# A row-recurrent convolution on one core: chain 1 starts 2 steps behind chain 0 instead of 23

**Profiler page.** The page is one execution under the profiler, slowest core; times in us unless marked ns, Lnnn a source line. Parts: engine busy times, 40 slices in busy tenths (PEclk is TensorE's granted clock), DMA queues, the critical chain, the costliest instruction groups (busy, mean ns, idle before and its releaser), DMA issues.

```text
span 2126.3 us, 31771 instructions
## 1 busy us (share of the span) xinstructions
PE 2019.9 (95%) x10066; PEld 1696.4 (80%) x10066; DVE 1875.2 (88%) x3864; ACT 1651.0 (78%) x3080; POOL 554.2 (26%) x341
## 2 busy tenths in 40 slices
PE   2888899999999999999999999999999999999998
PEld 0788777888888888888888888888888888888997
DVE  7888788988889888989888989998888999998997
ACT  6999988788888888588888888778887665654553
POOL 0122122222222222222222222222222222223222
PEclk7999999999999999999999999999999999999999
DMA  9576645465556656356555755445563342332322
GB/s 380 187 253 216 189 134 190 139 200 177 166 165 218 186 182 213 108 158 206 186 169 160 235 170 190 151 128 186 174 196 119 132 147 93 117 117 94 117 94 70
DMA packets 218565, 356.53 MB, mean 168 GB/s; under 512 B 5280, under 2 KB 201888, under 8 KB 218400
## 3 DMA queue, kind: packets, MB, share of 16 engines
q1 hardware_dynamic: 218400, 354.51, 51.6%
HBM read 236.52 MB, written 117.96 MB: 167 GB/s over the span
## 4 chain that ended last, share of the span: by engine, by line
PE 71%; ACT 14%; DVE 10%; issue 4%; DMA 0%; DVEq 0%; POOLq 0%; POOL 0%; ACTq 0%
PE y_ps L395 41%; PE one_ps L395 16%; PE minus_ps L395 14%; ACT xn L501 7%; ACT unused L558 4%; DVE z L745 3%; DVE e L755 2%; ACT unused L549 1%; DVE z L757 1%; ACT positive L529 1%; DVE e L768 1%; ACT positive L526 0%; DVE bn L643 0%; DVE ends L775 0%; DVE middle L761 0%
## 5 line engine op out<-in xcount | busy, mean ns | idle before, releaser
L385 POOL TENSOR_TENSOR xr<-positive,xr 128x800 f32<-128x800 f32 (+1 forms) x334 | 552.8, 1655 | 1565.8 <-DVE middle L761 1203.1
L395 PE MATMUL y_ps<-ends,w 128*128 128x264 f32 (+1 forms) x4008 | 803.2, 355 | 14.4 <-DVE ends L775 13.8
L395 PEld LDWEIGHTS y_ps<-ends,w 128*128 128x128 f32 x4008 | 671.2, 188 | 126.2 <-issue 24.3
L501 ACT ACTIVATE xn<-xr,norm 128x102 f32<-128x102 f32 x1528 | 766.1, 582 | 1.4 <-DVE norm L704 1.4
L395 PE MATMUL y_ps<-e,w 128*128 128x272 f32 (+1 forms) x2004 | 459.8, 365 | 42.1 <-DVE e L755 25.0
L395 PE MATMUL one_ps<-middle,w 128*128 128x272 f32 (+1 forms) x2004 | 458.1, 364 | 0.0
L395 PE MATMUL minus_ps<-middle,w 128*128 128x272 f32 (+1 forms) x2004 | 451.4, 361 | 0.0
L395 PEld LDWEIGHTS y_ps<-e,w 128*128 128x128 f32 x2004 | 342.0, 189 | 120.6 <-DVE e L755 53.2
L745 DVE SCALAR_TENSOR_TENSOR z<-y_ps,xn 128x864 f32<-128x864 f32 (+1 forms) x326 | 303.0, 930 | 127.5 <-PE y_ps L395 74.8
L395 PEld LDWEIGHTS one_ps<-middle,w 128*128 128x128 f32 x2004 | 342.7, 189 | 67.3 <-DVE middle L761 8.6
L395 PEld LDWEIGHTS minus_ps<-middle,w 128*128 128x128 f32 x2004 | 345.6, 189 | 58.3
(11 more groups left out here) (66 smaller groups left out, 682.3 us busy)
## 6 DMA issues: line engine op xcount, KB each, us to landing
xr<-in_x SPq DMA_DIRECT2D x96, 1200.0 KB, 9.1
out<-xr SPq DMA_DIRECT2D x96, 1200.0 KB, 7.7
stat_in<-in_x SPq DMA_DIRECT2D x124, 900.0 KB, 5.6
xr<-in_x SPq DMA_DIRECT2D x4, 900.0 KB, 10.8
xr<-in_taps SPq DMA_DIRECT2D x1, 576.0 KB, 13.5
bias_col<-in_bias SPq DMA_DIRECT2D x1, 0.5 KB, 14.2
```

Source lines behind the costliest of these rows:

```text
L385: nc.gpsimd.tensor_tensor(x_row(c, n, lo, hi), positive[lane][:, lo:hi, :], x_row(c, n, lo, hi), ALU.add).then_inc(row_final[lane], 1)
L395: return nc.tensor.matmul(bank, weight, moving, start=start, stop=stop, skip_group_check=True)
L501: last = nc.scalar.activation(rows_n, rows, ACT.Identity, scale=norm[c][:, g % 2, 0, b:b + 1], bias=norm[c][:, g % 2, 1, b:b + 1])
```

**Old kernel.**

| | before |
|---|---|
| median of 3 runs | 2127.81 us (2127.01 to 2128.46) |
| the profiled execution | 2127.97 us, span 2126.3 us |
| busy: PE, DVE, ACT, POOL | 2019.9 us (95%), 1875.2 us (88%), 1651.0 us (78%), 554.2 us (26%) |
| chain of waits that ended last, share of the span | PE 71%, ACT 14%, DVE 10%, issue 4% |
| steps: with one chain, with both, with one chain | 23, 121, 23 |

**Task.**

```python
# x: (64, 128, 36, 100) f32; kernel: (128, 9, 1, 128); bias: (128,)
def _gn(v, G=32, eps=1e-5):               # group norm: 4 channels x 36 x 100 per image
    v = v.reshape(B, G, C // G, H, W)
    m, s = mean(v, (2, 3, 4)), var(v, (2, 3, 4))
    return ((v - m) / sqrt(s + eps)).reshape(...)

def step(carry, x_row):                   # one image row, all images: (64, 128, 100)
    out = relu(conv_row(x_row + carry) + bias)   # 9 taps along the row, 128 -> 128 channels
    return out, out

x = x + scan(step, 0, rows of _gn(x))     # 36 rows, each needs the one above
```

**Patch.**

`LEAD` goes from 23 to 2. The first group of chain 1 is no longer read by ScalarE alone within the steps: half of its images (0, 2, 4, 6) are read by VectorE with `bn_stats`, the others by ScalarE, directly behind those of chain 0 and interleaved with steps 0, 1 and 2 of chain 0. Chain 1's first row, in step 2, waits for them. The readings of the second groups of both chains follow one another from step 3 on, three in every third step and two in the others. Of the first chunk of chain 1 ScalarE normalises three images and VectorE five; of the second chunk of chain 0 ScalarE normalises all eight in step 2. A seventh slot is added; the slots beyond four lie in chunks of `xr` that are loaded once their last reading is done.

```diff
-    SLOTS, FIRST_SLOTS = 4, 6
+    SLOTS, FIRST_SLOTS = 4, 7
...
-    LEAD = 23
+    LEAD = 2
...
-                if len(readings[step]) == (3 if step >= late else 2):
+                while len(readings[step]) == (3 if step < H and step % R == 1 else 2):
...
-    read_from(1, 0, 0)
-    read_from(0, 1, 2 * G, late=LEAD)
+    read_from(0, 1, LEAD + 1)
+    read_from(1, 1, LEAD + 1)
     for g in range(2, GROUPS):
+        read_from(1, g, H * (g - 1) - 4)
         read_from(0, g, H * (g - 1) + AGGREGATE - 2 * G)
-    for g in range(1, GROUPS):
-        read_from(1, g, H * (g - 1) + AGGREGATE + 4)
...
+    def norm_part(c, k, at):
+        if c == 0 and k == 1:
+            return (0, G) if at == R - 1 else (0, 0)
+        return ((0, 3), (3, 6), (6, 8))[at]
...
-        FIRST_NORM = ((0, 2), (4, 6))
+        FIRST_NORM = ((0, 1), (4, 5))
+        FIRST_NORM_1 = (0, 3)
...
         def summed(c, g):
-            return range(0, G, 2) if c == 0 and g == 0 else range(G)
+            return range(G) if g else range(c, G, 2)
...
 # SyncE, ahead of the steps
+            for c in CHAINS:
+                for j in range(FIRST_SLOTS if c == 0 else 0, 2 * G - 2):
+                    load_half(c, 0, j)
+                load(c, 0)
+                for j in range(2 * G - 2, 2 * G):
+                    load_half(c, 0, j)
...
 # TensorE
+            def first_averages_1():
+                pe.wait_ge(one_taken[0], LEAD + 1)
+                average_means(1, 0)
+                average_variances(1, 0)
+                pe.wait_ge(var_eps[1], 1)
+
             for step in range(STEPS):
-                for lane in LANES:
-                    middle_products(lane, step)
+                middle_products(0, step)
+                if step == LEAD:
+                    first_averages_1()
+                middle_products(1, step)
...
 # ScalarE
+            def take_half(c, j):
+                take_sum(c, 0, j)
+                take_square_sum(c, 0, j)
...
+            halves_1 = [2 * b + half for b in summed(1, 0) for half in range(2)]
+            for j in halves_1[0:2]:
+                take_half(1, j)
+            take_one(0, 0)
+            take_one(1, 0)
+            take_half(1, halves_1[2])
+            positive_part(0, 0)
+            positive_part(1, 0)
+            take_half(1, halves_1[3])
+            take_one(0, 1)
+            take_one(1, 1)
+            for j in halves_1[4:6]:
+                take_half(1, j)
+            positive_part(0, 1)
+            positive_part(1, 1)
+
+            for step in range(LEAD, STEPS):
+                early, mid, late = normalised_in(step)
                 take_one(0, step)
+                if step == LEAD:
+                    for j in halves_1[6:]:
+                        take_half(1, j)
+                    roots(1, 0)
+                    normalise(1, 0, *FIRST_NORM_1).then_inc(first_norm_ready, 1)
...
 # VectorE
+            take_pieces(1, 0, 0, 2)
+            group_variance(0, 0)
+            take_pieces(1, 0, 2, PIECES)
+            variance_eps(0, 0)
+            take_pieces(1, 1, 0, 2)
+            scale_and_shift(0, 0)
...
+            take_pieces(1, 1, 2, PIECES)
+            for half in range(2):
+                take_pieces(1, 2 * pieced[1][1] + half)
+            row_ends(0)
+            for lane in LANES:
+                row_begins(lane, 1)
+            for half in range(2):
+                take_pieces(1, 2 * pieced[1][2] + half)
+            row_ends(1)
+            row_begins(0, LEAD)
+            for half in range(2):
+                take_pieces(1, 2 * pieced[1][3] + half)
+            put_together(1, pieced[1])
+            channel_stats(1, 0)
+            group_variance(1, 0)
+            variance_eps(1, 0)
+            scale_and_shift(1, 0)
+            dve.wait_ge(x_loaded[1][0], 16)
+            dve.wait_ge(stats_step[1], STAT_STEPS)
+            normalise_first(1, range(FIRST_NORM_1[1], G))
...
+            row_begins(1, LEAD)
+
+            for step in range(LEAD, STEPS):
+                row_ends(step)
                 if step + 1 < STEPS:
                     for lane in LANES:
-                        input_row(lane, step + 1)
-                        middle_streams(lane, step + 1)
+                        row_begins(lane, step + 1)
```

More of the change, by code:

```diff
@@ L88, in conv_scan_kernel, with read_from @@
     readings = {step: [] for step in range(STEPS)}
-    def read_from(c, g, first, late=STEPS):
+    def read_from(c, g, first):
         step = first
@@ L248, in image_planes @@
                      xn[c][:, k % NS, :, 1:M, at:at + U - 1]))
-        FIRST_NORM = ((0, 2), (4, 6))
+        FIRST_NORM = ((0, 1), (4, 5))
+        FIRST_NORM_1 = (0, 3)
         half_slot, half_use = {}, {}
         uses = [0] * FIRST_SLOTS
+        CHUNK_OF_SLOT = {SLOTS: (0, 1), SLOTS + 1: (0, 2), SLOTS + 2: (1, 1)}
         def half_in(slot):
@@ L261, in half_in @@
                 return stat_in[:, slot, :]
-            first = HALF * (slot - SLOTS)
-            return xr[1][:, 0:XS - 1, :, :].rearrange("p s g n -> p (s g n)")[:, first:first + HALF]
+            c, k = CHUNK_OF_SLOT[slot]
+            return xr[c][:, k, :, :].rearrange("p g n -> p (g n)")[:, 0:HALF]
         def place_half(c, g, j, slot):
@@ L270, in conv_scan_kernel @@
         for c in CHAINS:
-            for g in range(GROUPS):
+            for j in range(2 * G):
+                place_half(c, 0, j, (2 * G * c + j) % FIRST_SLOTS)
+        first_uses = list(uses)
+        for c in CHAINS:
+            for g in range(1, GROUPS):
                 for j in range(2 * G):
-                    place_half(c, g, j, 2 * c + j % 2 if c or g else j % FIRST_SLOTS)
+                    place_half(c, g, j, 2 * c + j % 2)
         def summed(c, g):
-            return range(0, G, 2) if c == 0 and g == 0 else range(G)
+            return range(G) if g else range(c, G, 2)
         def summed_before(c, g):
@@ L324, in _ @@
             sp.dma_start(bias_col[:, :], bias.rearrange("(c one) -> c one", one=1)).then_inc(weights_loaded, 16)
[L325 to L337, removed]
+            for c in CHAINS:
+                for j in range(FIRST_SLOTS if c == 0 else 0, 2 * G - 2):
[3 more added lines that the diff above has]
+                    load_half(c, 0, j)
+            for slot in range(SLOTS, FIRST_SLOTS):
+                c, k = CHUNK_OF_SLOT[slot]
+                sp.wait_ge(stat_taken[slot], first_uses[slot])
+                load(c, k)
+                if slot == SLOTS:
+                    for j in range(2):
+                        load_half(0, 1, j)
             sp.wait_ge(weights_step, WEIGHT_STEPS)
-            for slot in range(SLOTS, FIRST_SLOTS):
-                sp.wait_ge(stat_taken[slot], uses[slot])
+            load(1, XS - 1)
+            for j in range(2):
+                load_half(1, 1, j)
             for step in range(STEPS):
@@ L355, in _ @@
                         load(c, k - 1 + XS)
-                if step in FIRST_LOADS:
-                    load(1, FIRST_LOADS.index(step))
             store(1, ALL_CHUNKS - 1)
@@ L571, in read, with normalised_in @@
                     take_sum(c, g, j)
[L574 to L585, removed]
+            def normalised_in(step):
+                early, mid, late = [], [], []
+                for c in CHAINS:
+                    k, at = divmod(step - LEAD * c, R)
+                    if not 0 <= k < ALL_CHUNKS - 1:
+                        continue
+                    first, end = norm_part(c, k + 1, at)
+                    if step >= ROWS:
+                        mid.append((c, k + 1, first, end))
+                    elif c == 0:
+                        early.append((c, k + 1, first, min(first + 1, end)))
+                        mid.append((c, k + 1, first + 1, end))
+                    else:
+                        split = first + (at == R - 1)
+                        mid.append((c, k + 1, first, split))
+                        late.append((c, k + 1, split, end))
+                return [[part for part in parts if part[2] < part[3]] for parts in (early, mid, late)]
+            def take_half(c, j):
+                take_sum(c, 0, j)
+                take_square_sum(c, 0, j)
             act.wait_ge(warmed, 1)
@@ L590, in _ @@
                 for half in range(2):
-                    take_sum(0, 0, 2 * b + half)
-                    take_square_sum(0, 0, 2 * b + half)
+                    take_half(0, 2 * b + half)
             roots(0, 0)
@@ L599, in _ @@
             act.wait_ge(weights_loaded, 32)
-            for step in range(STEPS):
-                take_one(0, step)
+            halves_1 = [2 * b + half for b in summed(1, 0) for half in range(2)]
[15 more added lines that the diff above has]
+                early, mid, late = normalised_in(step)
+                take_one(0, step)
+                if step == LEAD:
[3 more added lines that the diff above has]
+                    normalise(1, 0, *FIRST_NORM_1).then_inc(first_norm_ready, 1)
```

(85 more changed lines are left out.)

**Outcome.** Faster: a run takes 2.5% less time than it did.

| | before | after |
|---|---|---|
| median | 2127.64 us (2127.01 to 2128.46) | 2073.92 us (2073.1 to 2074.7) |
| ratio to before, 95% interval | | 0.9747 [0.973, 0.9764] |
| span of the profiled execution | 2126.3 us | 2071.3 us |
| busy: PE, DVE, ACT, POOL | 2019.9, 1875.2, 1651.0, 554.2 us | 1989.3 (96%), 1857.4 (90%), 1600.6 (77%), 546.5 us (26%) |
| PE's share of the chain of waits | 71% | 93% |

The change gained 53.7 us. The forecast was 2102 us (2090 to 2117): the right side, half the size.

A forecast was written before the change was run, and what follows sets the result against it. TensorE was taken to set the pace in the body: 102 + 142 x 13.85 + 8.56 + 14.6 = 2092 us; 6 us for third readings, 2 us for step 2 and 1.5 us beyond the span gave 2102 us, range 2090 to 2117.

The forecast's parts named there:

- A full step costs 13.85 us, before and after: Kernel body: TensorE sets the pace, 13.85 us for each step with whole rows in both lanes, taken for 142 steps.
- 56 us from turning 46 shared steps into 4 and 121 full into 142: Start and end: fewer shared steps remove 347 us, 21 more full steps add 291 us, so 56 us gained.
- Chain 1's first row begins near 102 us: Start, step 2: readings, outputs and waits last to about 93 us, then 5 us to normalisation and 4 us for normalising.
- Step 2 costs 2 us more: Step 2: it also normalises all of chain 0's second chunk, a debt of 2 us.
- A third reading in every third step costs 6 us: Early steps: a third of some 28 now has three readings, at 0.7 us a step, 6 us in all.
- The 174 matmuls: Kernel before, steps with three readings: TensorE issued 174 matmuls in 42 us instead of 183, taken as 0.7 us a step.
- The rival in which chain 1 starts at 125 us: Start: ScalarE and VectorE starve behind seven slots, triple readings cost 1.8 us each; end near 2132 us, slower given 0.03.
- Its steps of 15.3 us by a third reading: Early steps, in the rival: each triple reading costs the full 1.8 us, with steps to 15.3 us as at 272 us before.

**Why the prediction had the right side and half the size.**

The kernel took 2127.6 us before and 2073.9 us after; the forecast was 2102 us. The main cause of the measured 53.7 us is two gains in one diff, and the forecast had only one of them. The first is the shift of the chains: with ScalarE's old order of normalising put back into the changed kernel it took 2097.2 us, so the shift alone gained 30.5 us. The second is the new order in which ScalarE normalises: put alone into the kernel before it gave 2107.1 us, 20.6 us less than 2127.7; in the changed kernel, which has more full steps, it is worth 23.3 us (2097.2 to 2073.9).

**"A full step costs 13.85 us, before and after": the step that failed.** The forecast took the mean of the 121 steps in which both lanes carry a whole row (13.854 us) for TensorE's pace and carried it over to 142. It wasn't TensorE's pace. VectorE's new row waited 28 times, 46 us in all, for images that ScalarE had yet to normalise. After the change there is no such wait from 150 to 2020 us, and TensorE is busy for all of a 42 us window; most steps take 13.60 us, and 141 of them 13.65 us on average. The new order moved one image (1.0 us) ahead of `plus_one`, ScalarE's copy of the second lane's products that stands between it and the next row, and gave the last third of chain 0's chunk two images instead of three. With the old order put back the steps took 13.84 us and 30 waits returned. The forecast gave the reordering no term. 142 x 0.17 us = 24 us is most of the 28 us by which it missed.

**"56 us from turning 46 shared steps into 4 and 121 full into 142": right in kind, too small.** Shared steps are those in which both lanes work on one row. The 21 at the start that went took 190.3 us (72.08 to 262.40 us), 9.06 us each and not 8.7; the 21 at the end took 7.83 us each. With the old order and `LEAD = 2` the full steps took 289.5 us more than before, so the turning was worth 190.3 + 164.4 - 289.5 = 65.2 us. The later start of chain 1 took 34.6 us of it (106.7 against 72.1 us), which leaves 30.6 us, as the medians say. The forecast's total was added up from the new kernel's own stretches, so this slip did not enter it. That the mean there is 13.84 us, nearly the forecast's 13.85, is partly luck: it holds one step of 19.2 us, and the mean before held five of 15.15 us. Without these, the steps took 13.81 and 13.80 us.

**"Chain 1's first row begins near 102 us": 4 us too early.** It came at 105.7 us. ScalarE was free at 54.2 us, not 55.6, since it now normalised two images ahead and not four, but it ended its last reading at 97.8 us instead of 93: beside the 28.5 us of reading, the outputs of the shared steps and their waits took 15 us, where 9 had been estimated. In 10 us of these it stood idle (5.5 us for VectorE's new rows, 4.5 us for products). Ahead of the first of those rows, in the chain of waits, stood nine pieces of VectorE's own `bn_stats` (4.8 us from 60.0 us) and 24 products that took 5.6 us at a granted clock of 0.51; what either of them is worth is not shown. The chain of small operations took 4.7 us and the normalising 3.3 us, where 5 and 4 had been estimated. The wait's price against a start without it is 105.7 - 72.1 = 33.6 us, 72.08 us being the second lane's row in step 2 before.

**"Step 2 costs 2 us more": 4.4 us.** It took 18.25 us. ScalarE normalised seven images of chain 0's second chunk behind `plus_one` (6.8 us), and `plus_one` came late since TensorE ran its first two blocks at half its clock, 3.06 and 2.93 us instead of 1.54. With idle matmuls in the wait the step took 15.5 us and the kernel 2069.4 us.

**"A third reading in every third step costs 6 us": nothing seen.** TensorE was busy for 42.00 of 42 us from 268 to 310 us, where every third step had three. With the old order and the same readings it was busy for 41.4 to 41.6 us in each of the five windows of 42 us from 142 to 352 us, against 41.6 us before in a stretch of two a step. The 174 matmuls that the forecast took the price from belong to a stretch with three readings in every step. Those steps, five of them at 15.15 us, are in the mean of 13.85 us already, so the forecast charged a part of this twice. What makes them that long is not shown: they were still at 14.9 us with the new order alone.

The rival in which chain 1 starts at 125 us did not come about, and the seven slots were not what held chain 1 up: from 54 to 100 us neither ScalarE nor VectorE waited for a transfer. (Its 2132 us left out the 2 us for step 2 and the 1.5 us beside the span that the forecast itself counts.) Its steps of 15.3 us by a third reading did not come either. The one step of that length behind step 2 was step 3, with 15.05 us, and it took 13.39 us with the idle matmuls in the wait, so that was the clock.

**What to carry to other kernels.**

Before a mean duration is carried over from before to after, ask what waits it contains, and whether the diff touches the engine that they wait for: here TensorE was busy for 95% of the time, and a full step still had 1.5% to give. Split the steps by the distance from one row's start to the next before the mean is taken: here 13.4, 13.6 and 14.55 us stood in turn, and five steps of 15.15 us at the start. Read a diff that reorders one engine's work in every step as a change of its own, with its own term: what stands between an input being ready and the consumer's start, times how often. When two chains are brought closer to save half-filled steps, the price is the stretch in which the second waits, and the first work after an idle TensorE.

**What the runs showed of the hardware.**

TensorE's clock in the wait. In the changed kernel TensorE was busy for 0.56 us from 92 to 100 us and for 0.59 us from 100 to 106 us; the columns of this view are the busy us of PE, PEld, DVE, ACT and POOL, then the granted clock:

```profile
92.00:100.00 8.00, 0.56 (x2) 0.50 (x2) 2.44 (x14) 5.91 (x8) 0.00 (x0) 0.80 0.98 362
100.00:106.00 6.00, 0.59 (x2) 0.50 (x2) 4.73 (x19) 3.74 (x9) 0.00 (x0) 0.50 1.07 365
106.00:110.00 4.00, 2.31 (x5) 1.85 (x6) 3.93 (x7) 0.40 (x1) 0.80 (x1) 0.50 1.05 417
```

With eight idle matmul blocks put into that stretch:

```profile
92.00:100.00 8.00, 3.50 (x10) 1.38 (x8) 1.21 (x9) 6.17 (x8) 0.00 (x0) 0.96 1.03 371
100.00:106.00 6.00, 5.67 (x8) 2.69 (x9) 4.73 (x19) 3.75 (x9) 0.00 (x0) 0.50 1.07 385
106.00:110.00 4.00, 3.59 (x13) 2.03 (x12) 3.93 (x7) 0.39 (x1) 0.81 (x1) 0.97 0.63 259
```

The idle matmuls did not hold the clock (0.50 from 100 to 106 us, behind the gap in which the means are awaited); they took the low stretch upon themselves, and the products behind them ran at 0.97. 0.50 is the level of 1.2 GHz and 1.00 that of 2.4 GHz. The Trainium skill, "TensorE: Matmul & The Clock Gate", Part 1, says that the throttled clock is the default and that activity releases it; the trace agrees, with 3.06 us for six matmuls behind the idle stretch and 1.64 us for the same six behind the idle matmuls. What I hadn't expected is that this is worth 4.6 us on a path that ScalarE seemed to set: its 6.8 us of normalising starts only when the slow block's output is there.
